# Layer-0 cross attention: keys of two batches from one set of matmuls, and a later write of the normalised x

**Profiler page.** The page is one execution under the profiler, slowest core; times in us unless marked ns, Lnnn a source line. Parts: engine busy times, 40 slices in busy tenths (PEclk is TensorE's granted clock), DMA queues, the critical chain, the costliest instruction groups (busy, mean ns, idle before and its releaser), DMA issues. The chain is left out here.

```text
span 2203.7 us, 72560 instructions
## 1 busy us (share of the span) xinstructions
PE 1979.2 (90%) x29880; PEld 1465.4 (66%) x29880; DVE 1379.0 (63%) x4046; ACT 872.5 (40%) x1566; POOL 624.0 (28%) x1232
## 2 busy tenths in 40 slices
PE   6999999978999999678999999997888857999977
PEld 4666666657888888567677777775777744554545
DVE  4777777764566666522677777774555535666636
ACT  2444444433444444212434444342444523444422
POOL 2333333322122222300431111111222226555422
PEclk9999999998999999889999999998999978999998
DMA  6000000002000000021000000000000000000000
GB/s 260 0 0 0 0 0 0 0 1 92 1 7 7 5 5 6 10 62 41 25 10 0 0 0 0 0 0 1 1 0 0 0 1 1 0 0 0 0 5 33
DMA packets 21017, 31.72 MB, mean 14 GB/s; under 512 B 3115, under 2 KB 15060, under 8 KB 20424
## 3 DMA queue, kind: packets, MB, share of 16 engines
q1 hardware_dynamic: 18312, 24.22, 3.1%
q0 software_dynamic: 2624, 6.36, 0.9%
HBM read 21.33 MB, written 9.44 MB: 14 GB/s over the span
## 5 line engine op out<-in xcount | busy, mean ns | idle before, releaser
L1104 DVE RECIPROCAL x_rden<-x_den 128x256 f32<-128x256 f32 x64 | 112.2, 1753 | 62.9 <-ACT x_den L1049 60.6
L2179 DVE TENSOR_REDUCE f_q_pad<-f_rows_ps 128x16 f32<-128x2048 f32 x32 | 73.4, 2293 | 77.8 <-PE f_rows_ps L1961 77.8
L1420 POOL TENSOR_TENSOR t_rstd<-t_mv,g_consts 128x1 f32<-128x1 f32 x32 | 33.5, 1048 | 298.1 <-DVE t_mv L1681 298.1
L1880 POOL TENSOR_TENSOR f_gain<-f_gain,g_consts 128x20 f32<-128x20 f32 x32 | 114.1, 3566 | 2.5
L1666 DVE RECIPROCAL t_rden<-t_den 128x256 f32<-128x256 f32 x64 | 111.0, 1735 | 3.6 <-ACT t_den L1622 3.6
L2085 ACT ACTIVATE f_probs<-f_cols_ps 128x1024 f32<-128x1024 f32 x64 | 62.0, 1021 | 82.3 <-PE f_cols_ps L1979 82.3
L2085 ACT ACTIVATE x_probs<-x_cols_ps 77x1024 f32<-77x1024 f32 x64 | 61.8, 1015 | 53.5 <-PE x_cols_ps L1984 53.5
L1615 ACT ACTIVATE t_w_a<-t_score_ps 128x1024 f32<-128x1024 f32 x64 | 65.6, 1024 | 40.7 <-PE t_score_ps L1521 37.2
L1659 DVE SCALAR_TENSOR_TENSOR t_w_a<-t_w_a,g_consts 128x1024 f32<-128x1024 f32 x64 | 77.1, 1205 | 2.3 <-ACT t_w_b L1616 2.3
L537 ACT ACTIVATE a_probs<-a_wide_ps 128x1024 f32<-128x1024 f32 x64 | 62.0, 1021 | 28.8 <-PE a_wide_ps L395 28.8
L826 POOL COPY x_cT<-g_ctxT 128x77 f32<-128x77 f32 (+1 forms) x32 | 8.0, 249 | 230.5 <-PE x_wide_ps L917 230.5
(11 more groups left out here) (428 smaller groups left out, 5536.8 us busy)
## 6 DMA issues: line engine op xcount, KB each, us to landing
g_m_w<-in_m_w SPq DMA_DIRECT2D x2, 2048.0 KB, 18.3
expert_slots<-x_zero SPq DMA_DIRECT2D x8, 320.0 KB, 3.3
m_tok<-expert_slots SPq DMA_DIRECT2D x8, 320.0 KB, 3.5
expert_results<-m_res SPq DMA_DIRECT2D x8, 320.0 KB, 2.8
g_x<-in_x SPq DMA_DIRECT2D x4, 512.0 KB, 5.3
out<-g_x SPq DMA_DIRECT2D x8, 256.0 KB, 2.0
g_ctxT<-in_ctxT SPq DMA_DIRECT2D x1, 1232.0 KB, 8.6
g_x_wkv<-in_x_wkv SPq DMA_DIRECT2D x1, 1024.0 KB
```

Source lines behind the costliest of these rows:

```text
L1104: dve.reciprocal(rden[:, PAIR * u:PAIR * (u + 1), :], den[:, PAIR * u:PAIR * (u + 1), :]).then_inc(inverted[u], 1)
L1880: own(pool.tensor_tensor(gain[:], gain[:], G.c_mhalf[:].broadcast_to([P, QK]), ALU.pow))
L2179: dve.tensor_reduce(q_pad[:, par, :, :, HD].rearrange("p c l -> p l c"), rows_ps[:, :, 0:GROUPS * KEYS].rearrange("p l (c k) -> p l c k", ...
```

**Timings so far.**

| | before |
|---|---|
| time, median of three runs (lowest to highest) | 2222.28 us (2215.90 to 2224.09) |
| the profiled execution's own time, and its span | 2205.45 us, 2203.7 us |
| mean granted TensorE clock over the span | 0.962 of full speed |
| TensorE matmul busy, share of the span | 1979.2 us, 90% |
| TensorE weight loads (overlap the matmuls) | 1465.4 us, 66% |
| VectorE busy | 1379.0 us, 63% |
| ScalarE busy | 872.5 us, 40% |
| GpSimd busy | 624.0 us, 28% |
| layer-0 cross attention: first transpose of x, last output projection | at 502.0 us, at 919.8 us |

**Reference program.**

```python
def _L0_xattn_ref(x, context, mask, Wq, Wkv, Wo, bo):   # H = 16 heads, DH = 64
    q = x @ Wq                                          # (128 x 128) @ (128 x 1024), each batch
    k, v = jnp.split(context @ Wkv, 2, axis=-1)         # (77 x 128) @ (128 x 2048)
    q, k, v = (heads(q), heads(k), heads(v))
    sim = jnp.einsum('bhid,bhjd->bhij', q, k) * SCALE
    sim = jnp.clip(jnp.where(mask[:, None, None, :], sim, max_neg), -5.0, 5.0)
    out = jnp.einsum('bhij,bhjd->bhid', jax.nn.softmax(sim, axis=-1), v)
    return merge_heads(out) @ Wo + bo

x = _layernorm(x + _L0_xattn_ref(x, ctx_1024, mask_BxS2_bk1, ...), axis=-1)
probs = jax.nn.softmax(x @ Wr, axis=-1)                 # routing of the mixture of experts that follows
```

**Change tried.** The context of two batches is copied side by side (154 columns) into one of two buffers, `kT` holds two such pairs, and each turn makes four of the eight weight chunks of keys for both batches of a pair: the even turn the first four, the odd turn the other four. The keys are so made one turn further ahead. On VectorE the layer norm's two outputs are taken apart: `xr`, which TensorE transposes for routing, stays between the two halves, and the write of `G.x` goes behind the second half's normalisation; the residual waits for it.

```diff
@@ -757,8 +757,8 @@
     with ExitStack() as stack:
         sp_ = Space(nc, stack, "x0")
         sb, ps = sp_.sb, sp_.ps
-        xs, xT, xb, cT = sb("xs", [P, P]), sb("xT", [P, P]), sb("xb", [P, P]), sb("cT", [P, S2])
-        qT, kT, v = sb("qT", [P, CHUNKS, P]), sb("kT", [P, CHUNKS, S2]), sb("v", [S2, H * DH])
+        xs, xT, xb, cT = sb("xs", [P, P]), sb("xT", [P, P]), sb("xb", [P, P]), sb("cT", [P, 2, 2 * S2])
+        qT, kT, v = sb("qT", [P, CHUNKS, P]), sb("kT", [P, 2, CHUNKS, 2 * S2]), sb("v", [S2, H * DH])
         ceiling = sb("ceiling", [S2, NB])
         probs = sb("probs", [S2, 2, 2, GROUP, P])
         den, rden = sb("den", [P, GROUPS, P]), sb("rden", [P, GROUPS, P])
@@ -821,9 +821,9 @@
                 pool.wait_ge(s.xT_ps, b)
                 pool.tensor_copy(xs[:], G.x[:, b, :]).then_inc(s.xs_ready, 1)
 
-            def take_ctx(b):
-                pool.wait_ge(s.v_ps, b)
-                pool.tensor_copy(cT[:], G.ctxT[:, b, :]).then_inc(s.cT_ready, 1)
+            def take_ctx(b, pair):
+                pool.wait_ge(s.v_ps, b - 2)
+                pool.tensor_copy(cT[:, pair].rearrange("p (k t) -> p k t", k=2), G.ctxT[:, bass.ds(b, 2), :]).then_inc(s.cT_ready, 2)
 
             def residual(b):
                 pool.tensor_tensor(xb[:], G.x[:, b, :], G.x0_bo[:], ALU.add).then_inc(s.xb_ready, 1)
@@ -838,7 +838,8 @@
                 own.end()
 
             take_x(0)
-            take_ctx(0)
+            for pair in range(2):
+                pool.tensor_copy(cT[:, pair].rearrange("p (k t) -> p k t", k=2), G.ctxT[:, 2 * pair:2 * pair + 2, :]).then_inc(s.cT_ready, 2)
             residual(0)
             take_x(1)
 
@@ -862,8 +863,8 @@
                                         bounds_check=E * TILES * P - 1, oob_is_err=False).then_inc(scattered[j], 16)
 
             def body(b, at, turn):
-                if at < NB - 1:
-                    take_ctx(b + 1)
+                if at % 2 and at < NB - 4:
+                    take_ctx(b + 3, (at + 3) // 2 % 2)
                 if at < NB - 2:
                     take_x(b + 2)
                 if at == 8:
@@ -903,31 +904,34 @@
                                    G.x0_wq[:, c * P:(c + 1) * P], xT[:], start=True, stop=True)
                 mm.then_inc(s.q_ps, 1)
 
-            def keys(b):
-                pe.wait_ge(s.cT_ready, b + 1)
-                pe.wait_ge(exped[1], b)
-                for c in range(CHUNKS):
-                    mm = pe.matmul(score_ps[1][:, c // GROUP, (c % GROUP) * S2:(c % GROUP + 1) * S2],
-                                   G.x0_wkv[:, c * P:(c + 1) * P], cT[:], start=True, stop=True)
+            def keys(b, at):
+
+                pe.wait_ge(s.cT_ready, b + 2 - at % 2)
+                if at >= 2:
+                    pe.wait_ge(exped[1], b - 1)
+                for n in range(GROUP):
+                    c = GROUP * (at % 2) + n
+                    mm = pe.matmul(score_ps[1][:, n // 2, n % 2 * 2 * S2:(n % 2 + 1) * 2 * S2],
+                                   G.x0_wkv[:, c * P:(c + 1) * P], cT[:, at // 2 % 2, :], start=True, stop=True)
                 mm.then_inc(s.k_ps, 1)
 
-            def values(b):
+            def values(b, at):
                 for k in range(2):
                     pe.wait_ge(normed[k], b)
-                    mm = pe.matmul(wide_ps[0:S2, k, :], cT[:], G.x0_wkv[:, H * DH + k * 512:H * DH + (k + 1) * 512],
+                    mm = pe.matmul(wide_ps[0:S2, k, :], cT[:, at // 2 % 2, at % 2 * S2:(at % 2 + 1) * S2], G.x0_wkv[:, H * DH + k * 512:H * DH + (k + 1) * 512],
                                    start=True, stop=True)
                 mm.then_inc(s.v_ps, 1)
 
-            def score(b, u):
+            def score(b, at, u):
                 if u == 0:
                     pe.wait_ge(s.q_ready, b + 1)
-                    pe.wait_ge(s.k_ready, b + 1)
+                    pe.wait_ge(s.k_ready, b + (1 if at == NB - 1 else 2))
                 for m in range(GROUP):
                     c = GROUP * u + m
                     for a in range(2):
                         half = slice(a * DH, (a + 1) * DH)
-                        mm = pe.matmul(score_ps[u][0:S2, a, m * P:(m + 1) * P], kT[half, c, :], qT[half, c, :], start=True, stop=True,
-                                       skip_group_check=True)
+                        mm = pe.matmul(score_ps[u][0:S2, a, m * P:(m + 1) * P], kT[half, at // 2 % 2, c, at % 2 * S2:(at % 2 + 1) * S2],
+                                       qT[half, c, :], start=True, stop=True, skip_group_check=True)
                 mm.then_inc(scored[u], 1)
 
             def sum_and_mix(b, u):
@@ -960,12 +964,14 @@
 
             turn_x(0)
             queries(0)
-            keys(0)
+            keys(0, 0)
             pe.wait_ge(s.xT_ready, 1)
             turn_x(1)
-            score(0, 0)
-            score(0, 1)
-            values(0)
+            pe.wait_ge(s.k_ready, 1)
+            keys(1, 1)
+            score(0, 0, 0)
+            score(0, 0, 1)
+            values(0, 0)
 
             def turn_routed(b):
                 pe.wait_ge(s.xr_ready, b + 1)
@@ -985,8 +991,8 @@
                 if left:
                     queries(b + 1)
                 sum_and_mix(b, 0)
-                if left:
-                    keys(b + 1)
+                if left == 2:
+                    keys(b + 2, at + 2)
                 sum_and_mix(b, 1)
                 if at >= 1:
                     pe.wait_ge(s.r_ready, b)
@@ -999,9 +1005,9 @@
                 if left == 2:
                     turn_x(b + 2)
                 if left:
-                    score(b + 1, 0)
-                    score(b + 1, 1)
-                    values(b + 1)
+                    score(b + 1, at + 1, 0)
+                    score(b + 1, at + 1, 1)
+                    values(b + 1, at + 1)
                 if left == 2:
                     pe.wait_ge(s.xT_ready, b + 3)
                 if at >= 1:
@@ -1031,9 +1037,10 @@
                 act.wait_ge(s.q_ps, b + 1)
                 act.copy(qT[:].rearrange("p (k c) t -> p k (c t)", k=2), score_ps[0][:]).then_inc(s.q_ready, 1)
 
-            def k_out(b):
+            def k_out(b, at):
                 act.wait_ge(s.k_ps, b + 1)
-                act.copy(kT[:].rearrange("p (k c) t -> p k (c t)", k=2), score_ps[1][:, :, 0:GROUP * S2]).then_inc(s.k_ready, 1)
+                act.copy(kT[:, at // 2 % 2, GROUP * (at % 2):GROUP * (at % 2 + 1), :].rearrange("p (k c) t -> p k (c t)", k=2),
+                         score_ps[1][:, :, 0:GROUP * S2]).then_inc(s.k_ready, 1)
 
             def v_out(b):
                 act.wait_ge(s.v_ps, b + 1)
@@ -1052,8 +1059,9 @@
             act.activation(two[:], two[:], ACT.Exp).then_inc(s.two_out, 1)
             xT_out(0)
             q_out(0)
-            k_out(0)
+            k_out(0, 0)
             xT_out(1)
+            k_out(1, 1)
             exps(0, 0)
             exps(0, 1)
             v_out(0)
@@ -1072,8 +1080,8 @@
                 if left:
                     q_out(b + 1)
                 sums_out(b, 0)
-                if left:
-                    k_out(b + 1)
+                if left == 2:
+                    k_out(b + 2, at + 2)
                 sums_out(b, 1)
                 if left == 2:
                     xT_out(b + 2)
@@ -1112,6 +1120,7 @@
 
             def residual(b):
                 own = Own(dve, s.own_res, 1, b, G.spare[:])
+                dve.wait_ge(s.x_out, b)
                 dve.wait_ge(s.y_ps, b + 1)
                 dve.wait_ge(s.xb_ready, b + 1)
                 dve.tensor_tensor(r[:], y_ps, xb[:], ALU.add).then_inc(s.r_ready, 1)
@@ -1120,10 +1129,12 @@
                 dve.bn_aggr(mv[:], stats[:]).then_inc(s.stats_ready, 1)
                 own.end()
 
-            def norm_x(b):
+            def norm_routed(b):
                 dve.wait_ge(s.rstd_ready, b + 1)
                 dve.wait_ge(s.rT_ps, b)
                 dve.tensor_scalar(xr[:], r[:], mv[:, 0:1], rstd[:], ALU.subtract, ALU.mult).then_inc(s.xr_ready, 1)
+
+            def norm_x(b):
                 dve.tensor_scalar(G.x[:, b, :], r[:], mv[:, 0:1], rstd[:], ALU.subtract, ALU.mult).then_inc(s.x_out, 1)
 
             own = Own(dve, s.own_bank, 8, 0)
@@ -1198,9 +1209,11 @@
                 reciprocals(b, 0)
                 normalise(b, 0)
                 if at >= 1:
-                    norm_x(b - 1)
+                    norm_routed(b - 1)
                 reciprocals(b, 1)
                 normalise(b, 1)
+                if at >= 1:
+                    norm_x(b - 1)
                 if at < NB - 1:
                     clip(b + 1, 0)
                     clip(b + 1, 1)
@@ -1212,6 +1225,7 @@
             over_quads(dve, NB, body)
             residual(NB - 1)
             logit_out(NB - 2, NB - 2)
+            norm_routed(NB - 1)
             norm_x(NB - 1)
             logit_out(NB - 1, NB - 1)
             choose_expert(NB // 4 - 1)
```

**After the run.**

| | before | after |
|---|---|---|
| time, median of four runs each (lowest to highest) | 2222.27 us (2215.90 to 2224.09) | 2198.07 us (2193.61 to 2199.56) |
| the profiled execution's own time, and its span | 2205.45 us, 2203.7 us | 2199.56 us, 2197.7 us |
| mean granted TensorE clock over the span | 0.962 | 0.958 |
| cross attention: first to last start of an output-projection matmul | 524.8 to 919.8: 395.0 us | 532.8 to 911.1: 378.3 us |
| the rest of the span | 1808.7 us | 1819.4 us |

The account below looks back on a forecast made before the run. The prediction took TensorE to bound the cross attention's turn. Thirty turns at 0.53 us gave 16 us, less about 1 us at the start: 15 us off 2222.28, so 2207 us, range 2199 to 2216.

Parts of the forecast that it names:

- TensorE bounds the cross attention: Cross attention, from one turn's queries to the next: TensorE runs matmul groups one behind the other, 12.77 us a turn.
- Eight passes over 154 columns replace sixteen over 77: Keys on TensorE: sixteen passes take 2.01 us, eight would take 1.17 us, so 0.84 us less a turn.
- A pass over 77 columns is paced by something other than its columns: Keys on TensorE: 0.126 us a pass, as long as the queries' passes over 128 columns, 0.122 us.
- The transpose of `xr` becomes the next limit: Transpose of the routed x: could start at about 711.31 us, but VectorE finishes `xr` at 711.49; gain capped at 0.66 us.
- 0.53 us a turn comes out: Turn of the cross attention: gain taken as 0.53 us, in each of the thirty turns that make keys.
- a handover: Ahead of the `xr` transpose: an allowance taken off the 0.66 us cap, leaving 0.53 us.
- The later write of x is off TensorE's path: VectorE's layer norm: moving the write of x only leaves VectorE's second reciprocal earlier, off TensorE's path.
- The start costs about 1 us more: Start of the cross attention: two half sets of keys with a copy between them, about 1 us more.
- The sum is 15 us off 2222.28: Whole kernel: 30 x 0.53 = 16 us gained, about 1 us lost at the start, giving 2207 us.
- The strongest way to a loss: Keys on TensorE: passes not overlapping weight loads, some 0.28 us each, giving 2229 us; chance of over 0.5% slower 0.04.

**Why the prediction was right about the cause and short on the size.**

The main cause of the measured gain is that TensorE needs 0.70 us less for the keys in each turn of the cross attention, that is from one batch's queries to the next batch's. Of this, 0.55 us comes out. The turn is then held by `xr`, the normalised x that TensorE transposes for routing. In the traces this is 16.7 us from the first to the last output projection (395.0 to 378.3 us).

- *TensorE bounds the cross attention, 12.77 us a turn.* Right for the kernel before. With the keys of two batches made together and nothing else changed, the turn fell to 12.21 to 12.29 us and the stretch from first to last output projection to 378.6 us, as with the full change.
- *Eight passes over 154 columns replace sixteen over 77 and save 0.84 us a turn.* Mis-sized: 0.70 us, from 1.94 to 1.24 us. The prediction compared lengths, and took a group to be its passes alone. With eight passes over 77 columns the group took 1.04 us, so eight passes are worth 1.94 - 1.04 = 0.90 us, 0.1125 each, and by these two sizes 0.14 us of the group stay however many passes it has. A pass over 154 columns comes to (1.24 - 0.14) / 8 = 0.1375 us, near the 0.146 estimated.
- *A pass over 77 columns is paced by something other than its columns.* Right: halving the columns from 154 to 77 took only 0.025 us off a pass, 0.1375 to 0.1125. What paces it no run shows, as none changed the weights. The Trainium skill, "TensorE: Matmul & The Clock Gate", section "LDWEIGHTS (loading the stationary operand)", has a weight load take time by its columns; an estimate from its formula is 107 ns for 128. The pace of 0.1125 us is near that, while a single load of the keys' weights lasts 0.192 us in the trace before (median), and sixteen of them, overlapping, 1.86 us.
- *The transpose of `xr` becomes the next limit: `xr` comes no sooner, so a new wait caps the gain.* Right: `xr` was done 6.05 us after the queries' start before the change (711.49 - 705.44) and 6.04 after it (711.83 - 705.79). With the next x transposed ahead of `xr`, which fills the wait, the turn fell to 12.07 us, the full 0.70 under 12.77; so the wait was worth 0.15 us, where 0.31 was allowed for it. With half of the key columns left out the keys took another 0.20 us less and the turn did not fall at all (12.21).
- *0.53 us a turn comes out.* Near, 0.55 measured, and the mis-sized keys did not need luck to leave it so: the cap hangs on `xr` and not on the keys. Before the change `xr` was there 0.66 us before its transpose started; less a handover, this is the gain, whether the keys save 0.70 or 0.90 us. The 0.14 us that the keys saved too little came off the wait and not off the gain. The size of the handover was luck: 0.13 us was taken with no row behind it, 0.11 came.
- *The later write of x is off TensorE's path.* Right: alone it left the turn at 12.77 us and the time at a ratio of 0.9996 (0.9977 to 1.0015).
- *The start costs about 1 us more.* Near: from the first transpose of x to the first output projection it was 22.8 us before (502.0 to 524.8) and 23.5 after (509.3 to 532.8), 0.7 more. It goes with the clock as well: at a granted clock of 0.85 to 0.87 two traces with the old keys took 22.8 and 23.0 us and four with the paired keys 23.5 to 24.0; at 0.72 to 0.73 one of each took 26.1 and 25.8.
- *The sum is 15 us off 2222.28, so 2207 us, from 2199 to 2216.* The sum fits the traced stage, 16 us (16.7, less the 0.7 at the start), and falls short of the timed runs: 24 us between the medians, 2198.07 us being 0.9 us under the range, and 22 us by the ratio of 0.9903. The sum took the rest of the program as fixed, and this step failed. The code outside of the stretch took 1808.7 to 1825.0 us in eight traces, by and large longer in those with a lower mean granted clock. The kernel before took 2205.45 to 2224.09 us in five executions, the profiled one and the four timed ones; its median was 2222.27 us in these four and 2214.51 us in 22 later ones. In that later series the paired keys alone gained 7 to 18 us by the interval, and 11 to 18 us where executions of equal mean clock are compared (0.960: 2192.15 and 2192.84 us against 2210.38 to 2211.47). Whether all that the first comparison shows beyond 16 us is such variation is not settled by a run; its interval, 15 to 28 us, holds the traced 16.
- *The strongest way to a loss, passes that do not overlap with their weight loads at 0.28 us each,* did not come: the eight took 1.31 us in all.

**What to carry to other kernels.**

Where narrow float32 matmuls run one weight block each, as the 77 columns here, price a pass by the pace between instructions and not by its columns: putting two narrow operands side by side under one weight block halved the passes and cost 22% more for each (0.1375 against 0.1125 us). When the engine that bounds a loop gets shorter, look for the first operand that it will now ask for too early; the time at which that operand is ready sets the gain. Then put an instruction that is ready ahead of that wait: here swapping two transposes gave the last 0.15 us a turn, while cutting a group of matmuls in two to the same end cost as much as it gave.

**What the runs showed of the hardware that was not expected.**

A group of matmuls has a cost of its own: scores in two groups of 16 instructions took 1.03 us each to the next start, in one group of 32 they took 1.90, and the keys' fixed share came out at 0.14 us. What this cost is made of is not shown. And the same matmuls near the start of the program, ahead of all that the change touches, ran at little more than half the rate in some executions: the second batch's projection took 0.92 us in the trace before and 1.66 us in the trace after. The granted clock does not show it: it is 1.00 around both rows (29 to 31 us and 31 to 33 us). Of the eight traces four have the projection at 0.92 us and their first residual sum at 51.8 to 52.7 us, and four have it at 1.66 and at 55.4 to 58.5, with paired and with old keys in either set. The cause is open. First TensorE in the timeline of the kernel before at 20 to 45 us, then in that of the kernel after:

```profile
25.05 1.12 PE L382 MATMUL a_in_ps<-g_consts,a_qk_pad 128*128 128x128 f32 x4 [0.44 <-DVE a_qk_pad L614]
...
29.29 0.92 PE L348 MATMUL a_in_ps<-g_a_w,a_xT 128*128 128x387 f32 x2
```

```profile
25.86 1.11 PE L382 MATMUL a_in_ps<-g_consts,a_qk_pad 128*128 128x128 f32 x4 [0.45 <-DVE a_qk_pad L614]
...
31.56 1.66 PE L348 MATMUL a_in_ps<-g_a_w,a_xT 128*128 128x387 f32 x2
```

The trace after is 0.8 us behind at the first of these rows (25.86 - 25.05) and 2.3 us behind at the last that both show (31.56 - 29.29), and so on to the 5.3 us by which its first residual sum came later; a comparison of two single traces by their spans would have put it down to the change.
